# Attention with a conditioned layer norm: half of the softmax row sums go from a POOL and TensorE chain to ScalarE, ahead of the exponentials of each step

## The chip, the cores and the metric

The kernel runs on one core of a Trainium2 chip. The time is device microseconds (us) of one execution: the median of 3 runs, and beside it one profiled execution from which all rows come. Engines: PE is TensorE, DVE is VectorE, ACT is ScalarE, POOL is GpSimd, SP issues most DMAs. Each engine runs its own instructions in the order in which they are written; engines wait for each other by semaphores.

## What is computed

The input x is 4 x 1024 x 512 in float32. The reference, cut to what matters:

```python
h = gamma * ln + beta                              # layer norm, gain and bias from cond
qkv = (h @ Wqkv.T + bqkv).reshape(B, N, 16, 32, 3) # 16 heads of 32
energy = einsum('bhqd,bhkd->bhqk', q, k)
att = softmax(energy, axis=-1) / D ** 0.5
out = einsum('bhqk,bhkd->bhqd', att, v) ... @ Wp.T + bp
h1 = out + hidden
return gamma * norm(h1) + beta + h1                # the same norm once more
```

So there are 64 heads (4 batches x 16) of 1024 queries by 1024 keys. The softmax needs, for each query, the maximum of its energies and the sum of the exponentials.

## The kernel before

The program is written by hand, engine by engine, in a fixed order. After the weights are prepared and some tiles projected ahead (the lead, up to about 150 us), there are 16 iterations `i` of 4 heads `s` of 8 steps `k`. A *step* is the unit of the order on every engine.

For one head the energies are made twice. As A (queries on the partitions, 128 queries by 512 keys per matmul, `a_item`, L744, into one of two PSUM banks `ps_a` in turn): DVE takes the maximum of each half row (`ring_item`, L1237), then joins the two halves and negates (`max_negated`, L1254). The eight columns of maxima are turned on PE (`L738`), split in two parts by DVE (`ring_row`, L1244, L1246) and sent by DMA into two extra rows of `q_stack`. And as S^T (keys on the partitions, 128 keys by 512 queries, `turned_scores`, L758, into one of three banks `ps_st`): the extra rows subtract the maximum, so that ACT can take the exponential without a bias (`exps`, L1013) into a slab `p[k]` of 1024 queries.

From the slabs PE makes the output (`weighted`, L775, four column groups of 32 side by side, into `ps_o`) and the row sums: POOL adds slabs in pairs (`pair_add`, L1509), and PE multiplies each pair by a matrix of constants (`pair_sums`, L788, into `ps_s`). ACT copies `ps_o` (L988) and `ps_s` (L993) out.

What PE emits in step k is: `project("start")`, A item, S^T of step k+1 first half, `project("mid")`, A item, S^T of step k+1 second half, then in odd steps the pair sums and `weighted` for two slabs, then `project("end")`, and in step 4 the turn of the maxima. A belongs to the next head or the one after it. `project` is work of other tiles: query, key and value projections (L709, L656) in iterations 0 to 10, the output projection in the last head of iterations 4 to 14; all of it lies in even steps but for two transposes at the start of steps 0 and 1 of an iteration. Each S^T matmul waits (`ST_AFTER`) until the exponential that read the same `ps_st` bank, three S^T matmuls before, is done.

Of the kernel before, what the change touches and what calls it, by code (L numbers as in the profile page):

```python
# [44 lines left out]
PAIR_ADD_STEP = {0: 2, 2: 3, 4: 0, 6: 1}  # L45
# [18 lines left out]
def conditioned_attention(nc, x, cond, ln_g, ln_b, Wg, bg, Wb, bb, Wqkv, bqkv, Wp, bp, out):  # L64
# [33 lines left out]
    with ExitStack() as ctx:  # L98
# [8 lines left out]
        ps_a = ctx.enter_context(nc.psum_tensor("ps_a", [128, 2, 512], F32))  # L107
        ps_o = ctx.enter_context(nc.psum_tensor("ps_o", [128, 512], F32))
        ps_s = ctx.enter_context(nc.psum_tensor("ps_s", [128, 512], F32))
# [18 lines left out]
        half_max = sb("half_max", [128, 2, 16])  # L128
        neg_max = sb("neg_max", [128, 2, 8])
        max_rows = sb("max_rows", [8, 2, 2, 128], FR)  # L130
# [58 lines left out]
        a_used = sem("a_used")  # L189
        max_chain = sem("max_chain")  # L190
# [3 lines left out]
        pair_added = sem("pair_added")  # L194
# [102 lines left out]
        A_LEAD = 16 + 8 + 1  # L297

        def lead_item(k):

            return ([(0, q) for q in range(16)] + [(1, q) for q in range(4)] + [(0, 16)]
                    + [(1, q) for q in range(4, 8)])[k]

# [3 lines left out]
        LEAD_SPAN = {s + 2: (2 * s, 2 * s + 2) for s in range(9)} | {  # L307
            11: (18, 20), 12: (20, 21), 13: (21, 23), 14: (23, 25)}

        def ring_items(k):  # L310

            if k < 4:
                return [(2 * k, 1, 8 + 2 * k), (2 * k + 1, 1, 9 + 2 * k)]
            items = {4: [(8, 2, 0), (9, 2, 1), (10, 1, 16)], 5: [(11, 2, 2), (12, 2, 3)],
                     6: [(13, 2, 4), (14, 2, 5)], 7: [(15, 2, 6), (16, 2, 7)]}
            return items[k]

        def ring_uses(i, s, k, last):

            uses = []  # L320
            for pos, ahead, item in ring_items(k):
                if last and s + ahead > 3:
                    continue

                gone = 2 if last and s == 2 and item == 16 else 0
                uses.append((i + (s + ahead) // 4, (s + ahead) % 4, item,
                             A_LEAD + 17 * (4 * i + s) + pos - gone, (A_LEAD + 17 * s + pos) % 2))
            return uses
# [9 lines left out]
        W_BANK = [ps_st[:, 0, :], ps_st[:, 1, :], ps_st[:, 2, :], ps_s[:]]  # L338
        LEAD_BANK = W_BANK + [ps_st[:, 0, :], ps_st[:, 1, :], ps_w[:], ps_o[:]]
        LEAD_BEFORE = [4 - 8, 5 - 8, 2 - 8, 3 - 8, 0, 1, 6 - 8, 7 - 8]  # L340
# [11 lines left out]
        FIN_BANK = [ps_st[:, 0, :], ps_st[:, 1, :], ps_st[:, 2, :], ps_a[:, 0, :], ps_a[:, 1, :], ps_w[:], ps_s[:], ps_o[:]]  # L352
        RING_ALL = max(use[3] for s in range(4) for k in range(8) for use in ring_uses(LAST, s, k, True)) + 1
# [5 lines left out]
        def _(sp):  # L359
# [77 lines left out]
            def store_row(v, s):  # L437

                sp.wait_ge(max_chain, 3 * v + 3)
                for part in range(2):  # L440
                    sp.dma_start(q_stack[96 + part:97 + part, s, :].bitcast(F32),
                                 max_rows[:, s % 2, part, :].bitcast(F32)).then_inc(row_in[s % 2], 16)
# [9 lines left out]
            def store_sums(v, s):  # L452

                slot = s % 2
                sp.wait_ge(s_taken, v + 1)
# [56 lines left out]
            def store_fin(v, s):  # L512

                slot = s % 2
                sp.wait_ge(s_taken, v + 1)
# [42 lines left out]
            def iteration(i, tiles, norms, outs, first=False, last=False, gather=False):  # L558
                pair = i - FIRST_OUTS
                for s in range(4):  # L560
                    u = 4 * i + s
                    for k in range(8):
# [21 lines left out]
                        if k == 7 and last and s > 0:  # L584
                            store_fin(u - 1, (s + 3) % 4)
                        elif k == 7 and not (first and s == 0):
                            store_sums(u - 1, (s + 3) % 4)
# [61 lines left out]
        def _(pe):  # L649
# [80 lines left out]
            def a_item(g, s, item, m, parity):  # L730


                v = 4 * g + s
                need(pe, a_used, m - 1)
                if item == 16:

                    pe.wait_ge(max_chain, 3 * v + 1)
                    pe.transpose(ps_a[0:8, parity, 0:128], neg_max[:, s % 2, :], f_ident).then_inc(a_ready, 1)  # L738
                    return
                t, half = item // 2, item % 2  # L740
                if item == 0:

                    pe.wait_ge(qk_in[s], 96 * g + 96)
                pe.matmul(ps_a[:, parity, :], q_stack[0:96, s, t * 128:(t + 1) * 128],  # L744
                          k_stack[0:96, s, half * 512:(half + 1) * 512], start=True, stop=True).then_inc(a_ready, 1)

            def turned_scores(g, s, k, e):

                if k == 0 and e == 0:

                    pe.wait_ge(row_in[s % 2], 64 * g + 32 * (s // 2) + 32)
                    if isinstance(g, int) and (g, s) == (0, 0):

                        pe.wait_ge(ones_set, 1)
                        pe.wait_ge(tile_ev, 8 * (LEAD - 1) + 6 + PAIR_BEFORE)
# [847 lines left out]
```

## Time and profile before

| | |
|---|---|
| median of 3 runs | 1467.18 us (1466.33 to 1473.64) |
| the profiled execution | 1469.42 us, its span in the trace 1467.8 us |
| PE, matmuls busy | 1376.5 us (94%) |
| DVE, ACT, POOL busy | 918.7 (63%), 708.4 (48%), 1004.2 us (68%) |
| mean granted clock of TensorE | 0.977 of full |

Busy time is the union of an engine's instructions. A matmul's busy time covers its whole way through the array, so that matmuls that follow each other overlap in it; how fast PE goes is read from the distance of the starts. Work beside the bound costs nothing; a wait counts only where the engine that bounds the stretch waits.

### The profile page before, as it was taken

To read this page: it belongs to the slowest core of one execution; us is meant where nothing else is said; L and a number is where in the kernel's file an instruction comes from. 1 tells how busy PE (TensorE), PEld (TensorE's weight loads), DVE (VectorE), ACT (ScalarE), POOL (GpSimd) and SP (SyncE) were. 2 spreads that over 40 slices of the span, in tenths; PEclk is the share of its full clock that TensorE was granted. 3 is DMA by queue.
4 is the path that set the end of the run, shared out by engine and by line. 5 is a ranking of instruction groups with operands and counts; after the bars stand their busy time and mean duration, and the time that the engine had idled before them with its cause. 6 is when DMAs were issued, how large, how long until landed. Compare 5 with 4: busy or idle time off the path is not lost.

```text
span 1467.8 us, 35271 instructions
## 1 busy us (share of the span) xinstructions
PE 1376.5 (94%) x10884; PEld 906.9 (62%) x10884; DVE 918.7 (63%) x1634; ACT 708.4 (48%) x1371; POOL 1004.2 (68%) x763
## 2 busy tenths in 40 slices
PE   6898999999999999999999999999999989898994
PEld 4888666656565767666666767666555545544562
DVE  5345766666666666666666666666666666666525
ACT  4121455555555545555454545555454545454441
POOL 2443455656565778688786978776898777778935
PEclk9899999999999999999999999999999999999997
DMA  7567533333434444455354444435453323332221
GB/s 232 149 185 224 130 97 100 100 98 102 114 101 115 118 121 137 117 139 141 108 144 122 135 110 136 116 113 141 116 134 85 103 85 102 86 101 87 76 60 61
DMA packets 216697, 174.01 MB, mean 119 GB/s; under 512 B 105492, under 2 KB 186516, under 8 KB 216632
## 3 DMA queue, kind: packets, MB, share of 16 engines
q1 hardware_dynamic: 214456, 166.83, 42.4%
q0 software_dynamic: 1984, 6.29, 1.2%
q8 instruction: 35, 0.57, 0.2%
q14 instruction: 30, 0.25, 0.1%
q10 hardware_dynamic: 192, 0.07, 0.0%
HBM read 113.29 MB, written 58.51 MB: 117 GB/s over the span
## 4 chain that ended last, share of the span: by engine, by line
PE 60%; POOL 18%; issue 12%; POOLq 3%; DVE 3%; DMA 1%; ACT 1%; SPq 1%; DVEq 0%; ACTq 0%
PE ps_a L744 12%; PE ps_st L758 10%; PE ps_o L775 10%; POOL p L1509 9%; PE ps_w L709 7%; PE ps_w L656 7%; PE ps_s L788 6%; PE ps_st L709 3%; POOLq L1369 2%; DVE half_max L1237 1%; POOL y_t L1426 1%; POOL y_t L1424 1%; PE ps_w L822 1%; POOL oT_s L1400 1%; PE ps_s L709 1%
## 5 line engine op out<-in xcount | busy, mean ns | idle before, releaser
L1237 DVE TENSOR_REDUCE half_max<-ps_a 128x1 f32<-128x512 f32 x1024 | 670.1, 687 | 404.1 <-PE ps_a L744 403.6
L1013 ACT ACTIVATE p<-ps_st 128x512 f32<-128x512 f32 x1024 | 565.9, 597 | 458.8 <-PE ps_st L758 427.5
L1509 POOL TENSOR_TENSOR p<-p 128x1024 f32<-128x1024 f32 x248 | 591.0, 2386 | 265.9 <-PE ps_o L775 264.3
L744 PE MATMUL ps_a<-k_stack,q_stack 96*128 96x512 f32 x1024 | 449.7, 441 | 14.7 <-DVE half_max L1237 10.7
L758 PE MATMUL ps_st<-q_stack,k_stack 98*128 98x512 f32 x1024 | 409.8, 402 | 15.2 <-ACT p L1013 14.6
L744 PEld LDWEIGHTS ps_a<-k_stack,q_stack 96*128 96x128 f32 x1024 | 194.0, 190 | 186.3 <-issue 94.8
L775 PE MATMUL ps_o<-p,v_head 128*32 128x256 f32 x4096 | 273.4, 385 | 0.0
L758 PEld LDWEIGHTS ps_st<-q_stack,k_stack 98*128 98x128 f32 x1024 | 196.4, 192 | 49.2 <-ACT p L1013 28.2
L775 PEld LDWEIGHTS ps_o<-p,v_head 128*32 128x32 f32 x4096 | 134.5, 111 | 91.3 <-issue 5.3
L788 PE MATMUL ps_s<-p,root_s 128*32 128x256 f32 x1984 | 160.5, 395 | 11.1 <-POOL p L1509 9.7
L709 PEld LDWEIGHTS ps_w<-hT_s,wqkv_s 128*128 128x128 f32 x1056 | 144.3, 189 | 11.0
L709 PE MATMUL ps_w<-hT_s,wqkv_s 128*128 128x256 f32 x1056 | 148.5, 284 | 0.0
L788 PEld LDWEIGHTS ps_s<-p,root_s 128*32 128x32 f32 x1984 | 39.2, 108 | 101.5 <-issue 81.6
L656 PE MATMUL ps_w<-wqkv_s,hT_s 128*128 128x512 f32 x324 | 88.7, 399 | 0.0
L656 PE MATMUL ps_w<-wp_s,oT_s 128*128 128x512 f32 x288 | 79.6, 399 | 1.3 <-DVE h_t L1172 1.3
L656 PEld LDWEIGHTS ps_w<-wqkv_s,hT_s 128*128 128x128 f32 x324 | 60.1, 189 | 14.9
L656 PEld LDWEIGHTS ps_w<-wp_s,oT_s 128*128 128x128 f32 x288 | 53.5, 189 | 15.1 <-issue 1.7
L709 PE MATMUL ps_st<-hT_s,wqkv_s 128*128 128x256 f32 x360 | 49.1, 296 | 7.8 <-DVE hT_s L1136 7.8
L709 PEld LDWEIGHTS ps_st<-hT_s,wqkv_s 128*128 128x128 f32 x360 | 47.7, 202 | 9.5 <-DVE hT_s L1136 9.1
L1367 POOL TENSOR_TENSOR std_t<-mv_t,eps_s 128x1 f32<-128x1 f32 x32 | 6.0, 188 | 69.3 <-DVE mv_t L1096 69.3
L988 ACT ACTIVATE o_stage<-ps_o 128x256 f32<-128x256 f32 x63 | 24.2, 384 | 57.7 <-PE ps_o L775 57.7
L1387 POOL TENSOR_TENSOR h_tile<-h_tile,gq_s 128x512 f32<-128x512 f32 x32 | 41.1, 1283 | 15.0 <-DMA gq_s<-gain_bias_scratch 13.7
(167 smaller groups left out, 1004.3 us busy)
## 6 DMA issues: line engine op xcount, KB each, us to landing
qk_scratch<-qkT_s SPq DMA_DIRECT2D x108, 256.0 KB, 2.4
q_stack<-qk_scratch SPq DMA_DIRECT2D x192, 128.0 KB, 2.8
k_stack<-qk_scratch SPq DMA_DIRECT2D x192, 128.0 KB, 3.0
x_tile<-in_x SPq DMA_DIRECT2D x34, 256.0 KB, 5.0
gq_s<-gain_bias_scratch SPq DMA_DIRECT2D x16, 512.0 KB, 4.4
v_scratch<-v_parts SPq DMA_DIRECT2D x32, 256.0 KB, 3.3
v_head<-v_scratch SPq DMA_DIRECT2D x64, 128.0 KB, 2.1
att_scratch<-o_stage SPq DMA_DIRECT2D x240, 32.0 KB, 1.5
```

Source lines behind the costliest of these rows:

```text
L656: mm = pe.matmul(dst, left[:, lp, c, :], right[:, rp, c, :], start=(n == 0), stop=(n == 11))
L709: mm = pe.matmul(bank[:, part * 256:(part + 1) * 256], wqkv_s[:, lp, w, d, chunk * 128:(chunk + 1) * 128], hT_s[:, rp, d, :], start=(n == ...
L744: pe.matmul(ps_a[:, parity, :], q_stack[0:96, s, t * 128:(t + 1) * 128], k_stack[0:96, s, half * 512:(half + 1) * 512], start=True, stop=T ...
L758: pe.matmul(ps_st[:, ST_BANK[2 * k + e], :], k_stack[0:98, s, k * 128:(k + 1) * 128], q_stack[0:98, s, e * 512:(e + 1) * 512], start=True, ...
L775: mm = pe.matmul(ps_o[HD * e:HD * e + HD, 0:QW], v_head[:, s, k, :], p32[:, k, e * QW:(e + 1) * QW], start=(k == 0), stop=(k == 7))
L788: mm = pe.matmul(ps_s[HD * e:HD * e + HD, 0:QW], root_s[:], p32[:, 2 * j + 1, e * QW:(e + 1) * QW], start=(j == 0), stop=(j == 3))
L988: nc.scalar.activation(o_stage[:, s % 2, 0:QW], ps_o[:, 0:QW], ACT.Copy).then_inc(o_taken, 1)
L1013: nc.scalar.activation(p32[:, k, e * 512:(e + 1) * 512], ps_st[:, ST_BANK[2 * k + e], :], ACT.Exp).then_inc(exp_done, 1)
L1237: V.tensor_reduce(half_max[:, s % 2, item:item + 1], ps_a[:, parity, :], AX.X, ALU.max).then_inc(a_used, 1)
L1369: pool.drain()
L1387: G.tensor_tensor(h, h, gq_s[:, 0, :], ALU.mult).then_inc(ln_pool, 1)
L1509: G.tensor_tensor(p32[:, 2 * j + 1, :], p32[:, 2 * j, :], p32[:, 2 * j + 1, :], ALU.add).then_inc(pair_added, 1)
```

## The change

A gets a third bank. A *slab* of A is now 128 queries by all 1024 keys: keys 512 to 1023 in a bank of its own (`kept`, 0 or 2 in turn), keys 0 to 511 in bank 1, which all slabs share. DVE takes one negated maximum over both banks at once; `max_negated` is gone. ACT then runs the exponential over the kept bank in place, with the negated maximum as bias and the sum over the 512 keys accumulated into `col_sums` (`slab_sum`). That makes the row sums over keys 512 to 1023. In ACT's order `slab_sum` stands at the start of each step, ahead of the two `exps` of that step; in step k+1 it takes the slab that PE emits in step k. The row sums over keys 0 to 511 come from S^T slabs 0 to 3, which POOL adds in a chain of three (`slab_add`). Once per head, in step 1, PE joins both into the free half of `ps_o` (`row_sums`): `root_s` times the summed slab, and the broadcast `col_sums` times a scaled identity. `pair_sums`, the bank `ps_s` and its copy by ACT are gone; the copy of `ps_o` is 512 wide instead of 256 and waits for the row sums. In the last iteration PE no longer sums the slabs of the last two heads by itself.

```diff
-PAIR_ADD_STEP = {0: 2, 2: 3, 4: 0, 6: 1}
+SLAB_ADD_STEP = {4: 0, 6: 1, 7: 2}
...
+        def slab_of(i, s, k, last):
+            ahead, t = (1, 4 + k) if k < 4 else (2, k - 4)
...
+        def slab_banks(t):
+            return (0, 1) if t % 2 == 0 else (2, 1)
...
+            def a_half(g, s, t, half, slab, uses):
+                kept, shared = slab_banks(t)
+                if half:
+                    need(pe, a_summed, slab - 1)
...
+                else:
+                    need(pe, a_used, uses)
+                mm = pe.matmul(ps_a[:, kept if half else shared, :], q_stack[0:96, s, t * 128:(t + 1) * 128],
+                               k_stack[0:96, s, half * 512:(half + 1) * 512], start=True, stop=True)
+                if not half:
+                    mm.then_inc(a_ready, 1)
...
+            def turn(s, uses):
+                pe.wait_ge(a_used, uses)
+                pe.transpose(ps_a[0:8, 1, 0:128], neg_max[:, s % 2, :], f_ident).then_inc(a_ready, 1)
...
+            def row_sums(g, s):
...
+                pe.wait_ge(slab_added, 3 * v + 3)
+                pe.wait_ge(a_summed, 8 * v + 8)
+                for h in range(2):
...
+                    for e in range(4):
+                        pe.matmul(ps_o[HD * e:HD * e + HD, cols], root_s[:], p32[:, 3, e * QW + h * 128:e * QW + h * 128 + 128],
+                                  start=True, stop=False)
+                    for e in range(4):
+                        mm = pe.matmul(ps_o[HD * e:HD * e + HD, cols], col_sums[:, s, 2 * e + h:2 * e + h + 1].to_broadcast([128, HD]),
+                                       root_ident[:], start=False, stop=True)
...
                         project("start")
-                        for use in uses[:1]:
-                            a_item(*use)
+                        if slab:
+                            a_half(*slab, 1, number, uses)
...
                         project("mid")
-                        for use in uses[1:2]:
-                            a_item(*use)
+                        if slab:
+                            a_half(*slab, 0, number, uses)
...
+            def slab_sum(s, t, uses):
+                kept = slab_banks(t)[0]
+                act.wait_ge(a_used, uses)
+                nc.scalar.activation(ps_a[:, kept, :], ps_a[:, kept, :], ACT.Exp, bias=neg_max[:, s % 2, t:t + 1],
+                                     accum_out=col_sums[:, s, t:t + 1]).then_inc(a_summed, 1)
...
-                    exps(i, step, direct=last and s == 3)
+                    ahead, t = (1, 3 + k) if k < 5 else (2, k - 5)
+                    if not (last and s + ahead > 3):
+                        slab_sum((s + ahead) % 4, t, uses_before(i, s, k) - (1 if k == 5 else 0))
+                    exps(i, step)
...
-                V.tensor_reduce(half_max[:, s % 2, item:item + 1], ps_a[:, parity, :], AX.X, ALU.max).then_inc(a_used, 1)
...
+                V.tensor_reduce(neg_max[:, s % 2, t:t + 1], ps_a[:, low:low + 2, :].rearrange("p a n -> p (a n)"), AX.X, ALU.max,
+                                negate=True).then_inc(a_used, 1)
...
+            def slab_add(g, s, j):
+                if j < 2:
+                    pool.wait_ge(pv_done, 16 * g + 4 * s + j + 1)
+                if j > 0:
+                    pool.wait_ge(slab_added, 12 * g + 3 * s + j)
+                G.tensor_tensor(p32[:, j + 1, :], p32[:, j, :], p32[:, j + 1, :], ALU.add).then_inc(slab_added, 1)
```

ACT's order in steps 0 to 2 of the second head, before (`p` are the slabs of exponentials, `o_stage` the copy of the output):

```order
L1013 ACTIVATE p<-ps_st 128x512 [waits pair_added,st_ready]
L1013 ACTIVATE p<-ps_st 128x512 [waits st_ready]
L1013 ACTIVATE p<-ps_st 128x512 [waits sum_done,st_ready]
L1013 ACTIVATE p<-ps_st 128x512 [waits st_ready]
L1013 ACTIVATE p<-ps_st 128x512 [waits pair_added,st_ready]
L1013 ACTIVATE p<-ps_st 128x512 [waits st_ready]
L988 ACTIVATE o_stage<-ps_o 128x256 [waits pv_done]
```

The same place now:

```order
L981 ACTIVATE ps_a,col_sums<-ps_a,neg_max 128x512 [waits a_used]
L1005 ACTIVATE p<-ps_st 128x512 [waits slab_added,st_ready]
L1005 ACTIVATE p<-ps_st 128x512 [waits st_ready]
L981 ACTIVATE ps_a,col_sums<-ps_a,neg_max 128x512 [waits a_used]
L1005 ACTIVATE p<-ps_st 128x512 [waits slab_added,st_ready]
L1005 ACTIVATE p<-ps_st 128x512 [waits st_ready]
L981 ACTIVATE ps_a,col_sums<-ps_a,neg_max 128x512 [waits a_used]
L1005 ACTIVATE p<-ps_st 128x512 [waits slab_added,st_ready]
L1005 ACTIVATE p<-ps_st 128x512 [waits st_ready]
L975 ACTIVATE o_stage<-ps_o 128x512 [waits sum_done,pv_done]
```

Before, ACT waited only for S^T and for free slabs; now a wait for DVE's maximum (`a_used`) stands ahead of each pair of exponentials.

PE's order in step 1 of the same head, before:

```order
L744 MATMUL ps_a<-k_stack,q_stack 128x512 [waits a_used]
L758 MATMUL ps_st<-q_stack,k_stack 128x512 [waits exp_done]
L744 MATMUL ps_a<-k_stack,q_stack 128x512 [waits a_used]
L758 MATMUL ps_st<-q_stack,k_stack 128x512 [waits exp_done]
L788 MATMUL ps_s<-p,root_s 32x256 [waits pair_added]
L788 MATMUL ps_s<-p,root_s 32x256 x3
L775 MATMUL ps_o<-p,v_head 32x256 [waits exp_done]
L775 MATMUL ps_o<-p,v_head 32x256 x7
```

The same place now (L734 is the A half, L755 S^T, L772 `weighted`):

```order
L734 MATMUL ps_a<-k_stack,q_stack 128x512 [waits a_summed]
L755 MATMUL ps_st<-q_stack,k_stack 128x512 [waits exp_done]
L734 MATMUL ps_a<-k_stack,q_stack 128x512 [waits a_used]
L755 MATMUL ps_st<-q_stack,k_stack 128x512 [waits exp_done]
L772 MATMUL ps_o<-p,v_head 32x256 [waits exp_done]
L772 MATMUL ps_o<-p,v_head 32x256 x7
L788 MATMUL ps_o<-p,root_s 32x128 [waits a_summed,slab_added,root_set]
L788 MATMUL ps_o<-p,root_s 32x128 x3
L791 MATMUL ps_o<-root_ident,col_sums 32x128 x4
L788 MATMUL ps_o<-p,root_s 32x128 x4
L791 MATMUL ps_o<-root_ident,col_sums 32x128 x4
```

The A and S^T matmuls keep their places; the sums leave steps 3, 5 and 7 and stand once, behind `weighted`, in step 1.

## Rows read from the trace of the kernel before

**Rows 1.** The page: busy us of each engine, share of the span, instructions.
```profile
PE 1376.5 (94%) x10884; PEld 906.9 (62%) x10884; DVE 918.7 (63%) x1634; ACT 708.4 (48%) x1371; POOL 1004.2 (68%) x763
```

**Rows 2.** Timeline, steps 4 to 6 of a head: start, duration, engine, line.
```profile
401.63 0.27 PE L738 MATMUL ps_a<-ident,neg_max 128*8 128x128 f32 x1
...
402.46 0.40 PE L744 MATMUL ps_a<-k_stack,q_stack 96*128 96x512 f32 x1
...
402.93 0.40 PE L744 MATMUL ps_a<-k_stack,q_stack 96*128 96x512 f32 x1
...
403.16 0.40 PE L758 MATMUL ps_st<-q_stack,k_stack 98*128 98x512 f32 x1
403.49 0.64 PE L788 MATMUL ps_s<-p,root_s 128*32 128x256 f32 x8
403.95 1.05 PE L775 MATMUL ps_o<-p,v_head 128*32 128x256 f32 x16
...
404.93 0.50 PE L744 MATMUL ps_a<-k_stack,q_stack 96*128 96x512 f32 x1
...
405.46 0.69 DVE L1237 TENSOR_REDUCE half_max<-ps_a 128x1 f32<-128x512 f32 x1 [0.42 <-PE ps_a L744]
```

**Rows 3.** Timeline, A in step 2 of the next head, and its turn.
```profile
414.76 0.50 PE L744 MATMUL ps_a<-k_stack,q_stack 96*128 96x512 f32 x1
...
416.07 0.40 PE L744 MATMUL ps_a<-k_stack,q_stack 96*128 96x512 f32 x1
...
421.47 0.27 PE L738 MATMUL ps_a<-ident,neg_max 128*8 128x128 f32 x1
```

**Rows 4.** Groups by form: busy us, mean ns, then idle time before them.
```profile
L1237 DVE TENSOR_REDUCE half_max<-ps_a 128x1 f32<-128x512 f32 x1024 | 670.1, 687 | 404.1 <-PE ps_a L744 403.6
...
L1013 ACT ACTIVATE p<-ps_st 128x512 f32<-128x512 f32 x1024 | 565.9, 597 | 458.8 <-PE ps_st L758 427.5 <-POOL p L1509 20.8 <-PE ps_s L800 2.8
...
L971 ACT ACTIVATE qkT_s<-ps_w,bqk_s 128x256 fp32r<-128x256 f32 x88 | 36.9, 470 | 14.5 <-PE ps_w L709 11.7
...
L988 ACT ACTIVATE o_stage<-ps_o 128x256 f32<-128x256 f32 x63 | 24.2, 384 | 57.7 <-PE ps_o L775 57.7
...
L1244 DVE CAST max_rows<-ps_a 8x128 fp32r<-8x128 f32 x64 | 17.8, 278 | 13.5 <-PE ps_a L738 13.5
...
L954 ACT ACTIVATE condT<-ps_w 128x16 f32<-128x16 f32 x1 | 0.2, 205 | 0.0
```

**Rows 5.** Timeline, an S^T matmul that waits for an exponential.
```profile
713.31 1.08 ACT L1013 ACTIVATE p<-ps_st 128x512 f32<-128x512 f32 x2
...
713.95 0.49 PE L758 MATMUL ps_st<-q_stack,k_stack 98*128 98x512 f32 x1 [0.48 <-ACT p L1013]
```

**Rows 6.** Timeline, iterations 11 to 14: turns of four heads.
```profile
1069.82 0.27 PE L738 MATMUL ps_a<-ident,neg_max 128*8 128x128 f32 x1 [0.17 <-DVE half_max L1237]
...
1086.42 0.28 PE L738 MATMUL ps_a<-ident,neg_max 128*8 128x128 f32 x1
...
1216.95 0.27 PE L738 MATMUL ps_a<-ident,neg_max 128*8 128x128 f32 x1 [0.17 <-DVE half_max L1237]
...
1292.12 0.27 PE L738 MATMUL ps_a<-ident,neg_max 128*8 128x128 f32 x1 [0.17 <-DVE half_max L1237]
```

**Rows 7.** Timeline, the A matmul after the turn of 1216.95.
```profile
1218.05 0.51 PE L744 MATMUL ps_a<-k_stack,q_stack 96*128 96x512 f32 x1
```

**Rows 8.** Stretches: length, busy per engine, then granted clock, DMA share, GB/s.
```profile
1276.00:1280.00 4.00, 1.75 (x26) 0.69 (x25) 0.95 (x2) 1.08 (x2) 3.97 (x3) 0.98 0.78 206
1280.00:1284.00 4.00, 4.00 (x14) 2.42 (x8) 2.31 (x4) 1.77 (x3) 3.29 (x2) 0.50 0.21 56
...
1260.00:1264.00 4.00, 3.25 (x24) 1.56 (x20) 3.53 (x7) 1.92 (x4) 3.25 (x4) 1.00 0.88 249
```

**Rows 9.** Timeline, an odd step behind a wait for POOL.
```profile
1204.64 1.04 PE L788 MATMUL ps_s<-p,root_s 128*32 128x256 f32 x8 [2.25 <-POOL p L1509]
...
1207.32 0.80 PE L744 MATMUL ps_a<-k_stack,q_stack 96*128 96x512 f32 x1
```

More of the change, by code:

```diff
@@ L834, in _ @@
             for step in range(LEAD_STEPS):
-                for m in range(*LEAD_SPAN.get(step, (0, 0))):
-                    v, item = lead_item(m)
-                    a_item(0, v, item, m, m % 2)
+                for use in LEAD_USES.get(step, ()):
+                    if use == "turn":
+                        turn(0, LEAD_TURN)
+                    else:
+                        for half in (1, 0):
+                            a_half(0, use // 8, use % 8, half, use, lead_count(use))
                 if step in LEAD_STAGE:
@@ L847, in iteration @@
                         step = 8 * s + k
-                        uses = ring_uses(i, s, k, last)
+                        slab = slab_of(i, s, k, last)
+                        number = LEAD_SLABS + 8 * (4 * i + s) + k
+                        uses = uses_before(i, s, k)
                         def project(at):
@@ L879, in iteration @@
                         project("mid")
-                        for use in uses[1:2]:
-                            a_item(*use)
+                        if slab:
+                            a_half(*slab, 0, number, uses)
                         if after:
                             turned_scores(*after, 1)
-                        if last:
-                            for use in uses[2:]:
-                                a_item(*use)
+                        if last and k == 4 and s < 3:
+                            turn((s + 1) % 4, uses + (1 if slab else 0))
                         before = (i - (s == 0), (s - 1) % 4)
@@ L904, in iteration @@
                                     weighted(*before, j + 8)
+                            if k == 1 and behind:
+                                row_sums(*before)
                         project("end")
-                        if not last:
-                            for use in uses[2:]:
-                                a_item(*use)
+                        if not last and k == 4:
+                            turn((s + 1) % 4, uses + 1)
                         project("last")
@@ L1285, in iteration @@
                         step = 8 * s + k
[L1286 to L1296 removed]
+                        slab = slab_of(i, s, k, last)
+                        uses = uses_before(i, s, k)
                         fill = TAKEN_AT.get(step)
```

231 lines of the change are left out of this document (85 added, 146 removed).

## The prediction

> **What bounds the kernel now.** I read the page first, then the timeline of two heads in the middle, then the groups by form, and last the stretches with the granted clock. The page gives PE 94% busy [rows 1], but that share alone sets no bound, since a matmul's 0.40 us overlaps the next. So look at the distance of the starts: in step 5 the second A matmul and the second S^T matmul start 0.23 us apart [rows 2], and nothing waits. From the turn of the maxima of one head to that of the next is 421.47 - 401.63 = 19.84 us [rows 2, 3]; PE goes through its list without a stop, and ACT waits 427.5 us of the span for S^T [rows 4]. PE is the bound in heads that carry projections. In iterations 11 to 14 heads without projections take 1086.42 - 1069.82 = 16.60 us [rows 6], with short waits for DVE.
>
> I call the four matmuls of a step A1, S0, A0, S1 (A1 fills the kept bank, A0 the shared one). Today S1 waits for an exponential that needs only an earlier S^T, so it is never late in these rows.
>
> **What the change takes from PE.** Four pair sums a head go, each 403.95 - 403.49 = 0.46 us [rows 2]. `row_sums` comes: 16 matmuls of 128 columns, as many columns as the 8 of 256 in `weighted`, which take 404.93 - 403.95 = 0.98 us [rows 2]. By the rate of the pair sums (half the columns in 0.46) it would be 0.92; if the doubled number of weight loads decides, 1.96. I take 0.98, the row of the same columns. PE thus loses 4 x 0.46 - 0.98 = 0.86 us of work a head.
>
> **What it puts in its place: a chain through four engines.** In step k PE emits A1, S0, A0 of slab k and then S1. ACT's step k+1 begins with the slab sum of slab k, and only behind it stand the two exponentials of that step. S1 of PE's step k+1 fills the bank that the first of these exponentials reads. So S1 in step k+1 cannot start before: A0 of step k ends, DVE takes the maximum, ACT does the slab sum, ACT does one exponential. Queued behind S1 on PE are `weighted` and the next A, and for that A again DVE and ACT wait: it is a loop that closes every two steps. Its terms:
>
> - A0 from start to end 0.40; to DVE's start 0.03 (404.93 + 0.50 against 405.46) [rows 2].
> - DVE's maximum over 1024: 687 ns at 512 and 278 ns at 128 columns give 1.065 ns a column, so 0.687 + 0.545 = 1.23 us [rows 4].
> - DVE to ACT: 0.05, taken near the 0.03 above and the 0.04 of ACT to PE below.
> - The slab sum: an exponential of 512 is 0.597; a bias read from memory adds 0.470 - 0.384 = 0.086 (256 columns with one and without) [rows 4]; 0.68. The accumulator is not in the trace: it costs nothing, or one more short instruction, 0.205 for the shortest of ACT [rows 4]. Two exponentials in 1.08 instead of 1.19 [rows 5] let the next start 0.11 early. Ends 0.57 and 0.89; no row is nearer to either, so I take the middle, 0.74.
> - The exponential 0.60 [rows 4], and to PE 0.04 (713.31 + 0.60 against 713.95) [rows 5].
>
> Sum from A0's start to S1's: 0.40 + 0.03 + 1.23 + 0.05 + 0.74 + 0.60 + 0.04 = 3.09 us, between 2.92 and 3.24. Without a wait PE would be there, in an even step k without projections behind S1, after some 1.2 us (five starts), and with half a projection (0.74, below) after 1.9: it will stand still.
>
> From S1 in an odd step to A0 of the next step: a weight load that could not run ahead 0.10 (0.50 against 0.40 busy), to the column groups 403.49 - 403.16 = 0.33, `weighted` 0.98, then A1 to A0 402.93 - 402.46 = 0.47 plus 0.10 for the same reason [rows 2]; together 1.98. Half a projection in between, in step 2 and 6: 416.07 - 414.76 = 1.31 against 0.57, so 0.74 [rows 3].
>
> **The four loops of a head,** A0 to A0:
>
> - step 2 to 4: 3.09 + 1.98 = 5.07.
> - step 6 to 0: S1 of step 7 opens the next head, and its bank is read by the second exponential of step 7, so 1.08 - 0.60 = 0.48 more [rows 5]: 5.55.
> - step 0 to 2: `row_sums` stands behind `weighted`: 5.07 + 0.98 + 0.74 = 6.79 (6.05 without projection).
> - step 4 to 6: the turn now uses the shared bank, so it waits for the maximum of slab 4: 0.40 + 0.03 + 1.23 + 0.05 + 0.10 = 1.81 after A0. From the turn to the next S1 is (402.46 - 401.63) + 0.47 + 0.23 = 1.53 [rows 2]: 3.34, later than the chain. Then 0.33 + 0.98 + 0.57 + 0.74: 5.96. Without projection A0 waits 1218.05 - 1216.95 = 1.10 for DVE's two row copies [rows 6, 7]: 1.81 + 1.10 + 0.23 + 1.88 = 5.02.
>
> A head with projections: 5.07 + 5.55 + 6.79 + 5.96 = 23.37 against 19.84, 3.53 more. A head without: 5.07 + 5.55 + 6.05 + 5.02 = 21.69 against 16.60, 5.09 more. What is moved besides lies beside this: the 512-wide copy of `ps_o` replaces two of 256 on ACT, which has over 2 us of slack in step 2, since `row_sums` holds PE then; POOL has three adds instead of four, wanted a head later; DVE's maximum over 1024 is cheaper than two over 512 (1.23 against 1.37). The turn's DMA into `q_stack` keeps two steps.
>
> **The sum.** Iterations 0 to 3 have three heads with projections and one without: 3 x 3.53 + 5.09 = 15.7, times 4 is 63. Iterations 4 to 10, four heads with: 14.1 x 7 = 99. Iterations 11 to 14, three heads without and one with, 3 x 21.69 + 23.37 = 88.4, against (1292.12 - 1069.82) / 3 = 74.1 with the waits for POOL that are in it [rows 6]: 14.3 x 4 = 57. Iteration 15 computes A only in its first half: 5. At the end the last head's sums wait for POOL's chain: 3. These two are guesses. Together 227: a span of 1467.8 + 227 = 1695.
>
> The clock comes on top. In 1280 to 1284 the granted clock is 0.50, that is 1.2 of 2.4 GHz, after PE was busy 1.75 of the 4 us before; after 3.25 of 4 busy around 1260 it is full [rows 8]. The odd step behind a 2.25 us wait took 1207.32 - 1204.64 = 2.68 from the sums to the next A, against 404.93 - 403.49 = 1.44 [rows 2, 9]: 1.24 more. The new waits of 1.2 to 1.9 us lie between these two cases. I take one such step in each of the 19 heads without projections and in the start of 11 iterations: 30 x 1.24 = 37. Span 1732; the execution stands 1469.42 - 1467.8 = 1.6 above its span, so 1734, say 1735 us. The profiled execution is 2 us above the median of before, which changes nothing at this size.
>
> **Rivals.** *The chain is hidden, and PE's shorter list decides* (faster): the condition is that S1 finds its exponential done, so chain below 1.2 to 1.9 us. For it speaks that ACT is busy 48% and DVE 63% [rows 1]. Against it: 1.23 + 0.60 + 0.60 alone are 2.43. Then 62 heads x 0.86 = 53 less: 1416. Chance 0.03.
>
> *Only heads without projections pay*, since ACT gains enough behind projections: 4 x 5.09 + 57 + 8 - 44 x 0.86 = 47 more, 1516. Against it: half a projection gives 0.74, the gap is 1.2. Chance 0.05; 0.02 more for a case in which both cancel.
>
> *The clock falls in most loops* (far slower): PE stops in every loop, four times a head. At 1.24 in each of the 4 loops of 19 heads and once in the other 45: 121 x 1.24 = 150, so 1695 + 150 + 1.6 = 1847. For it: the 0.50 row; against it: 3.25 busy of 4 kept the full clock [rows 8]. Chance 0.18. The Trainium skill, "TensorE: Matmul & The Clock Gate", section "A second HAM failure mode: psum-queue depth-cycling", says that short idles of PE between groups of matmuls, as PSUM banks are cycled, make the clock swing between its levels. By that rule this rival would hold, at 1847; the rows bear it out for an idle of 2.25 us, none shows it for the new lengths.
>
> **How the numbers follow.** My forecast has 0.72. Its low end: the accumulator free (3 loops x 60 heads x 0.17 = 31 less), no fall of the clock (37 less): 1666. Its high end: 0.15 more in these loops (27), half of the extra for weight loads (30): 1791. The range reaches to the clock rival and a little below the low end: 1650 to 1840. Within 0.5%, about what a measurement of this kernel tells from no change, lies almost nothing: faster 0.03, same 0.02, slower 0.95.
>
> **What would show it.** Right: PE's idle before S^T (L755), released by ACT, 1 us and more in most odd steps; a head near 23 us with projections and 21.7 without; ACT waiting for DVE's maximum ahead of the slab sum. The slab sum's own row gives its price, the two rows of `row_sums` theirs. Wrong: no idle there, heads of 19 us or less, or PE waiting for POOL's adds instead.

## The result, and the profile after

The changed kernel takes 1773.63 us (median of 4 runs, 1769.16 to 1777.43) against 1467.39 us for the kernel before (4 runs as well) on the same chip: a ratio of 1.2075 [1.2026, 1.2124]. The forecast was 1735, the range 1650 to 1840. The profiled execution has a span of 1775.2 us at a mean granted clock of 0.904 (before: 1467.8 and 0.977).

From the page of the kernel after, busy us of each engine with its share of the span, and then the chain that ended last, by engine; it answers to [rows 1]:

```profile
PE 1498.5 (84%) x10820; PEld 949.8 (54%) x10820; DVE 871.0 (49%) x1059; ACT 1027.1 (58%) x2335; POOL 871.7 (49%) x707
...
PE 59%; DVE 17%; ACT 11%; issue 7%; POOL 1%; DMA 1%; ACTq 1%; DVEq 1%; SPq 1%; POOLq 0%
```

No engine is busier than 84%, and DVE and ACT together hold 28% of the chain: what bounds the kernel is a chain through several engines. The groups by form of the kernel after (busy us, mean ns, then idle time ahead of them and what ended it) answer to [rows 4]:

```profile
L1237 DVE TENSOR_REDUCE neg_max<-ps_a 128x1 f32<-128x1024 f32 x512 | 626.6, 1224 | 708.2 <-PE ps_a L734 708.1
L1005 ACT ACTIVATE p<-ps_st 128x512 f32<-128x512 f32 x1024 | 553.2, 597 | 12.1 <-PE ps_st L755 12.0
...
L755 PE MATMUL ps_st<-q_stack,k_stack 98*128 98x512 f32 x1024 | 463.6, 454 | 166.8 <-ACT p L1005 166.5
L981 ACT ACTIVATE ps_a<-ps_a,neg_max 128x512 f32<-128x512 f32 x512 | 339.8, 664 | 525.0 <-DVE neg_max L1237 522.0
...
L981 ACT ACTIVATION_READ_ACCUMULATOR ps_a<-ps_a,neg_max 128x1 f32 x512 | 100.7, 197 | 0.0
```

The waits of PE in the kernel before, to compare with (S^T, A and the turn of the maxima):

```profile
L758 PE MATMUL ps_st<-q_stack,k_stack 98*128 98x512 f32 x1024 | 409.8, 402 | 15.2 <-ACT p L1013 14.6
...
L744 PE MATMUL ps_a<-k_stack,q_stack 96*128 96x512 f32 x1024 | 449.7, 441 | 14.7 <-DVE half_max L1237 10.7 <-DVEq L1249 0.5
...
L738 PE MATMUL ps_a<-ident,neg_max 128*8 128x128 f32 x64 | 17.4, 271 | 2.5 <-DVE half_max L1237 2.3
```

ACT's idle time ahead of the exponentials, 458.8 us before and nearly all of it for S^T, is 12.1. It waits 525.0 us ahead of the slab sum, for DVE's maximum, and PE waits 166.5 us ahead of S^T (L755) for the exponential behind it, where it waited 14.6 us before. One loop in the timeline of the kernel after, from A0 of one step to the A behind `row_sums` (start, duration, engine, line; idle time before in brackets):

```profile
700.55 0.40 PE L734 MATMUL ps_a<-k_stack,q_stack 96*128 96x512 f32 x1
...
700.98 1.23 DVE L1237 TENSOR_REDUCE neg_max<-ps_a 128x1 f32<-128x1024 f32 x1 [0.84 <-PE ps_a L734]
...
702.24 0.66 ACT L981 ACTIVATE ps_a<-ps_a,neg_max 128x512 f32<-128x512 f32 x1 [1.37 <-DVE neg_max L1237]
...
702.83 0.19 ACT L981 ACTIVATION_READ_ACCUMULATOR ps_a<-ps_a,neg_max 128x1 f32 x1
...
702.92 1.08 ACT L1005 ACTIVATE p<-ps_st 128x512 f32<-128x512 f32 x2
...
703.56 0.50 PE L755 MATMUL ps_st<-q_stack,k_stack 98*128 98x512 f32 x1 [0.28 <-ACT p L1005]
703.99 1.07 PE L772 MATMUL ps_o<-p,v_head 128*32 128x256 f32 x16
...
704.88 0.40 PE L788 MATMUL ps_o<-p,root_s 128*32 128x128 f32 x8
...
705.86 0.50 PE L734 MATMUL ps_a<-k_stack,q_stack 96*128 96x512 f32 x1
```

From A0 to S1 are 703.56 - 700.55 = 3.01 us, the forecast 3.09. Each link starts 0.02 to 0.04 us behind the end of the one before.

**Where the 307 us went.** The matmul that turns the maxima stands once in each head (L738 before, L742 after), so the distances of its starts in the timeline are the lengths of the heads. Taken over all 64, in us a head (each figure is a mean, so many heads in brackets):

| | with projections (29) | without, iterations 0 to 3 (4) | with the start of iterations 1 to 11 (11) | iterations 11 to 14 and the start behind (16) |
|---|---|---|---|---|
| before | 19.81 | 17.48 | 21.77 | 18.41 |
| after | 22.97 | 25.06 | 28.23 | 25.61 |
| difference in all | +92 | +30 | +71 | +115 |

These make 308; the lead and iteration 15 add 4 each, and what follows the last turn is 9 shorter, which gives the 307.

Heads with projections that hold no start of an iteration keep the full clock: in none of the 29 does a group of `weighted` run slowly, its matmuls starting 46 ns apart. Of the 64 groups in the 16 heads of the last column, 25 run at about 87 ns throughout, and so do 15 of the 44 in the 11 heads with a start, which carry projections too, and 4 of the 16 in the four heads of iterations 0 to 3. The stretch view (length, busy time of PE, PEld, DVE, ACT, POOL, then the granted clock, DMA share, GB/s) of the kernel after:

```profile
1270.00:1310.00 40.00, 32.10 (x162) 16.47 (x162) 15.81 (x16) 20.98 (x48) 21.84 (x13) 0.67 0.39 102
...
700.00:740.00 40.00, 35.79 (x280) 22.29 (x277) 20.87 (x24) 25.59 (x58) 17.77 (x15) 1.00 0.38 91
```

### The profile page after: what moved, and what is told of

The parts are those of the page before. It is cut to its first block, busy times and chain, and to the rows that moved or that the text cites. A ratio compares the mean times of both kernels' runs of the same rounds, so it can differ in the third digit from the quotient of the medians.

```text
span 1775.2 us, 35384 instructions
## 1 busy us (share of the span) xinstructions
PE 1498.5 (84%) x10820; PEld 949.8 (54%) x10820; DVE 871.0 (49%) x1059; ACT 1027.1 (58%) x2335; POOL 871.7 (49%) x707
## 4 chain that ended last, share of the span: by engine, by line
PE 59%; DVE 17%; ACT 11%; issue 7%; POOL 1%; DMA 1%; ACTq 1%; DVEq 1%; SPq 1%; POOLq 0%
PE ps_o L772 17%; DVE neg_max L1237 15%; PE ps_a L734 13%; PE ps_st L755 12%; ACT p L1005 7%; PE ps_w L703 5%; ACT ps_a L981 3%; PE ps_w L650 3%; PE ps_st L703 3%; PE ps_o L788 2%; PE ps_o L791 2%; DVEq L1095 1%; PE ps_a L742 1%; PE ps_w L813 1%; PE ps_w L692 1%
## 5 line engine op out<-in xcount | busy, mean ns | idle before, releaser
L1237 DVE TENSOR_REDUCE neg_max<-ps_a 128x1 f32<-128x1024 f32 x512 | 626.6, 1224 | 708.2 <-PE ps_a L734 708.1
L1492 POOL TENSOR_TENSOR p<-p 128x1024 f32<-128x1024 f32 x192 | 455.1, 2370 | 694.0 <-PE ps_o L772 689.0
L981 ACT ACTIVATE ps_a<-ps_a,neg_max 128x512 f32<-128x512 f32 x512 | 339.8, 664 | 525.0 <-DVE neg_max L1237 522.0
L755 PE MATMUL ps_st<-q_stack,k_stack 98*128 98x512 f32 x1024 | 463.6, 454 | 166.8 <-ACT p L1005 166.5
L1005 ACT ACTIVATE p<-ps_st 128x512 f32<-128x512 f32 x1024 | 553.2, 597 | 12.1 <-PE ps_st L755 12.0
L734 PE MATMUL ps_a<-k_stack,q_stack 96*128 96x512 f32 x1024 | 478.4, 469 | 37.0 <-DVE neg_max L1237 29.9
L755 PEld LDWEIGHTS ps_st<-q_stack,k_stack 98*128 98x128 f32 x1024 | 211.8, 207 | 296.0 <-ACT p L1005 278.4
L734 PEld LDWEIGHTS ps_a<-k_stack,q_stack 96*128 96x128 f32 x1024 | 209.2, 205 | 214.2 <-issue 75.6
L772 PE MATMUL ps_o<-p,v_head 128*32 128x256 f32 x4096 | 323.5, 441 | 0.0
L772 PEld LDWEIGHTS ps_o<-p,v_head 128*32 128x32 f32 x4096 | 116.9, 119 | 136.5 <-issue 70.7
L981 ACT ACTIVATION_READ_ACCUMULATOR ps_a<-ps_a,neg_max 128x1 f32 x512 | 100.7, 197 | 0.0
L788 PE MATMUL ps_o<-p,root_s 128*32 128x128 f32 x1024 | 60.4, 313 | 0.4 <-POOL p L1492 0.4
L791 PE MATMUL ps_o<-root_ident,col_sums 128*32 128x128 f32 x1024 | 59.4, 308 | 0.0
L975 ACT ACTIVATE o_stage<-ps_o 128x512 f32<-128x512 f32 x63 | 38.1, 604 | 32.9 <-PE ps_o L791 29.7
L1144 DVE SCALAR_TENSOR_TENSOR qkT_s<-ps_w,bqk_s,qkT_s 128x256 fp32r<-128x256 f32 x98 | 42.9, 479 | 25.9 <-ACT qkT_s L957 25.9
```

The lines of the kernel that those rows point to most:

```text
L734: mm = pe.matmul(ps_a[:, kept if half else shared, :], q_stack[0:96, s, t * 128:(t + 1) * 128], k_stack[0:96, s, half * 512:(half + 1) * 5 ...
L755: pe.matmul(ps_st[:, ST_BANK[2 * k + e], :], k_stack[0:98, s, k * 128:(k + 1) * 128], q_stack[0:98, s, e * 512:(e + 1) * 512], start=True, ...
L772: mm = pe.matmul(ps_o[HD * e:HD * e + HD, 0:QW], v_head[:, s, k, :], p32[:, k, e * QW:(e + 1) * QW], start=(k == 0), stop=(k == 7))
L788: pe.matmul(ps_o[HD * e:HD * e + HD, cols], root_s[:], p32[:, 3, e * QW + h * 128:e * QW + h * 128 + 128], start=True, stop=False)
L791: mm = pe.matmul(ps_o[HD * e:HD * e + HD, cols], col_sums[:, s, 2 * e + h:2 * e + h + 1].to_broadcast([128, HD]), root_ident[:], start=Fal ...
L981: nc.scalar.activation(ps_a[:, kept, :], ps_a[:, kept, :], ACT.Exp, bias=neg_max[:, s % 2, t:t + 1], accum_out=col_sums[:, s, t:t + 1]).th ...
```

## The experiments

All are edits of the kernel after unless said otherwise. Ratios are to the kernel before on the same chip.

**e1_behind: the slab sum behind the exponentials of its step.**

```diff
-                    slab_sum(...)
                     exps(i, step)
+                    slab_sum(...)
```

> Only the place of the slab sum changes: it stands behind the two exponentials of its step on ACT, with the same work everywhere. Theory (the loop through DVE's maximum and the slab sum ahead of the exponentials sets the time): S1 no longer waits for the maximum, PE decides again, a head with projections takes 19.84 - 0.86 plus some 0.6 for the turn behind the maximum of slab 4, so near 19.6 us; in all about 1465 us, between 1430 and 1490. Rival 1 (the added 340 + 101 us of ACT work or the other parts of the change cost the time, wherever the slab sum stands): within 2% of the changed kernel, 1740 to 1790. Rival 2 (half and half, the shared bank and the turn cost much themselves): 1520 to 1650.

Measured: 1503.28 us, 1.0204 [1.0184, 1.0223], just above the expected range. 270 of the 306 us are gone with one line moved. Groups of PE in this kernel:

```profile
L734 PE MATMUL ps_a<-k_stack,q_stack 96*128 96x512 f32 x1024 | 462.1, 453 | 53.2 <-DVE neg_max L1237 38.7 <-DVEq L1250 7.1 <-ACT ps_a L981 6.4
L755 PE MATMUL ps_st<-q_stack,k_stack 98*128 98x512 f32 x1024 | 414.7, 407 | 8.4 <-ACT p L1005 7.6 <-DMA q_stack<-max_rows 0.7
...
L742 PE MATMUL ps_a<-ident,neg_max 128*8 128x128 f32 x64 | 17.5, 273 | 36.5 <-DVE neg_max L1237 36.5
```

The wait of S^T for the exponential went from 166.5 to 7.6 us. What is left over the kernel before is a second wait, of A and of the turn for DVE's maximum: 75 us, where the same groups of the kernel before have 10.7 and 2.3. PE is busy 1353.0 us, 24 less than before, and 62 - 24 = 38 is about the 36 by which the spans differ (1503.8 and 1467.8). e5 and e6 take this up. The loop 4 to 6, which goes through the turn, takes 5.85 us in heads with projections here and in the kernel after, so the move opened the other three loops and not this one.

**e4_later: the slab sum ahead, but of the slab emitted two steps earlier instead of one.**

```diff
-                    ahead, t = (1, 3 + k) if k < 5 else (2, k - 5)
+                    ahead, t = (1, 2 + k) if k < 6 else (2, k - 6)
```

> The slab sum stays ahead of the exponentials, but each step takes the slab that PE emitted two steps earlier instead of one. Theory: the maximum is then always done when ACT comes to it, the loop is open, and the time is that of the kernel with the slab sum behind the exponentials, within 15 us, 1450 to 1500. Rival (the 0.75 us of ACT that stand ahead of each pair of exponentials delay S1 by themselves, whatever they wait for): 0.75 a loop, three loops a head stay, so some 100 us or more above the kernel with the slab sum behind.

Measured: 1548.45 us, 1.0527 [1.0487, 1.0566]: 45 above e1_behind, between the two expectations. Heads with projections take 19.88 us, as in e1_behind (19.87); the difference sits in the heads with an iteration's start, 26.47 against 23.03 us, 11 x 3.44 = 38. There ACT waits for the transposed rows of the next tile, with the slab sum behind that wait, and PE's A (A1, which fills the kept bank) waits for the slab sum. Timeline of e4_later at such a start:

```profile
843.46 0.60 ACT L950 ACTIVATE hT_s<-ps_w 128x512 fp32r<-128x512 f32 x1 [3.73 <-PE ps_w L692]
843.96 0.66 ACT L981 ACTIVATE ps_a<-ps_a,neg_max 128x512 f32<-128x512 f32 x1
...
844.78 0.51 PE L734 MATMUL ps_a<-k_stack,q_stack 96*128 96x512 f32 x1 [1.36 <-ACT ps_a L981]
```

**e9_later_split: e4_later, and the slab sum also ahead of that wait (steps 0 and 1).**

```diff
-                    if fill in (0, 1):
-                        tile_high(i + LEAD, fill)
                     ...slab_sum(...)
+                    if fill in (0, 1):
+                        tile_high(i + LEAD, fill)
                     exps(i, step)
```

> The kernel of e4_later (slab sum ahead of the exponentials, of the slab two steps back), with the same exchange in steps 0 and 1. Of the 45 us by which e4_later is longer than e1_behind, 38 lie in the 11 heads that hold the start of an iteration (26.5 against 23.0 us each): A1 waits there 1.4 us, twice, for a slab sum that stands behind ACT's wait for the transposed rows. Theory: with the slab sum ahead of that wait these 38 us go: 1505 to 1520, as e1_behind. Rival: the slab sum is in the way of the exponentials, whatever stands ahead of it: 1540 to 1550.

Measured: 1501.93 us, 1.0216 [1.0185, 1.0246], 3 below the expected range and as fast as e1_behind. The starts take 22.67 us. So a slab sum that stands first in each step costs no more than one that stands last, once what it needs is two steps old: it is the distance to what is waited for that decides, not the work put ahead.

**e3_short: the slab sum over 256 of the 512 keys.**

```diff
-activation(ps_a[:, kept, :], ps_a[:, kept, :], ...
+activation(ps_a[:, kept, 0:256], ps_a[:, kept, 0:256], ...
```

> The slab sum covers 256 of its 512 keys (the other 256 are left out of the row sums), nothing else changes. Theory: the slab sum lies in the loop; 256 columns fewer are 0.597 - 0.384 = 0.21 us, in three loops of 60 heads: 38 us faster than the changed kernel, between 25 and 60 with what the clock gives back. Rival (the slab sum is beside the path, DVE's maximum or PE decide): no difference, within 8 us.

Measured: 1710.49 us, 1.1625 [1.1577, 1.1673]; 63 less than the kernel after, 3 more than expected at most. The slab sum of e3_short:

```profile
L981 ACT ACTIVATE ps_a<-ps_a,neg_max 128x256 f32<-128x256 f32 x512 | 230.3, 450 | 564.7 <-DVE neg_max L1237 563.6
```

664 - 450 = 214 ns shorter, and a head with projections is 22.97 - 22.33 = 0.64 us shorter: 3 x 0.214. Loop by loop it is 0.21 in each of 6 to 0, 0 to 2 and 2 to 4 (means 5.50, 6.60 and 5.01 become 5.29, 6.38 and 4.80), and nothing in 4 to 6 (5.85 and 5.86). So it is three loops of four, as in the prediction, where the loop 4 to 6 is set by the turn and not by the slab sum.

**e7_half_max_ahead: DVE's maximum over the 512 columns of the shared bank alone.**

```diff
-tensor_reduce(..., ps_a[:, low:low + 2, :].rearrange("p a n -> p (a n)"), ...
+tensor_reduce(..., ps_a[:, slab_banks(t)[1], :], ...
```

> The changed kernel, slab sum ahead of the exponentials as it is, with DVE's maximum over the 512 columns of the shared bank alone (half of the keys are left out of the maximum). One term of the chain A0 to S1 falls from 1.23 to 0.69 us. Theory: the loop is closed in every two steps, so the 0.54 us come back in each of four loops of some 62 heads: 4 x 62 x 0.54 = 134 us less than 1774, 1640, and with a higher clock behind shorter waits down to 1600: 1600 to 1660. Rival: the exponentials are late because ACT has too much to do in a step, not because of the chain through DVE: 1750 to 1775.

Measured: 1577.08 us, 1.076 [1.072, 1.0799]; below the expected range. Heads with projections take 20.94 us, 2.03 less, and 4 x 0.54 = 2.16 was expected. Three loops give back 0.52 to 0.53 each, the loop 4 to 6 only 0.36: what DVE's maximum costs is paid in full in three loops and in part in the fourth. The rest came from heads in which the clock rose as well (iterations 11 to 14: 25.61 to 20.81 us; mean clock 0.904 to 0.962).

**e2_filled: idle PE time filled.** In odd steps of the heads s = 0 to 2 of iterations 11 to 14 PE gets three matmuls of 512 columns ahead of A0 and three behind it, all ahead of S1, whose result is not used.

```diff
+                            for n in range(3):
+                                pe.matmul(ps_w[:], wp_s[:, 0, 0, 0:128], wp_s[:, 0, 1, :], start=True, stop=True)
...
+                        fill_up(s, k)
                         if slab:
                             a_half(*slab, 0, number, uses)
+                        fill_up(s, k)
```

> The changed kernel, and in heads 0 to 2 of iterations 11 to 14, where PE waits without projections, six more matmuls of 512 columns (unused, into the bank of the projections) in each odd step, three ahead of A0 and three behind it, 1.4 us of work inside waits of 1.8 and 1.3 us. Theory (in these heads the granted clock falls to half because PE stands still too much, and that is what the forecast lacked): with more work the clock stays full there, the heads go from 24 to 28 us to about 21.5, and the kernel gets faster by 30 to 55 us, near 1730. Rival (the heads are long for another reason, a wait that is longer than worked out): no gain, or up to 10 us slower.

Measured: 1727.62 us, 1.1722 [1.1699, 1.1746]: 46 us faster with more work on PE. All of it is in iterations 11 to 14 (25.61 to 22.74 us a head, 16 heads: 46). The same stretch in e2_filled:

```profile
1270.00:1310.00 40.00, 36.42 (x292) 22.53 (x280) 18.26 (x18) 26.88 (x62) 27.86 (x17) 1.00 0.46 116
```

The granted clock is 1.00 where it was 0.67. The chain is as long as it was; the unused matmuls fill part of PE's waits in it. They cost something themselves, in the loop 4 to 6 through the turn. From A0 of step 4 to A0 of step 6, with PE at the full clock, first in the kernel after, then in e2_filled:

```profile
1246.29 0.40 PE L734 MATMUL ps_a<-k_stack,q_stack 96*128 96x512 f32 x1
...
1251.36 0.40 PE L734 MATMUL ps_a<-k_stack,q_stack 96*128 96x512 f32 x1
```

```profile
1271.19 0.40 PE L734 MATMUL ps_a<-k_stack,q_stack 96*128 96x512 f32 x1
...
1277.08 0.39 PE L734 MATMUL ps_a<-k_stack,q_stack 96*128 96x512 f32 x1
```

That is 5.07 against 5.89 us, so the 46 us are less than what the low clock costs.

**e5_turn: e1_behind with the turn one step earlier,** behind `weighted` of step 3.

```diff
-                        if not last and k == 4:
+                        if k == 3 and not (last and s == 3):
                             turn((s + 1) % 4, uses + 1)
```

> Order of e1_behind, with the turn of the maxima one step earlier (behind `weighted` of step 3, ahead of A0 of step 4, instead of behind the first half of step 4's projection). In e1_behind PE stands still 36.5 us ahead of the turn and 38.7 us ahead of A, both for DVE's maximum; in the kernel before 2.3 and 10.7. Theory: these 62 us, less 23 us of work that PE no longer has, are the 36 us by which that kernel is longer than the one before. Then the earlier turn, which finds the maximum of slab 3 nearly done (1.5 us of other work behind A0 of step 3), takes some 1.4 us from each of the 19 heads without projections and little from the others: near 1475 us (1460 to 1490), with the idle time ahead of the turn at 15 us or less. Rival: the lower granted clock alone makes the difference, and the place of the turn does nothing: 1498 to 1508.

Measured: 1503.7 us, 1.0247 [1.0214, 1.0279]: no gain, so this expectation failed. The time is in the range of the rival, but for another reason, as e6 shows. The wait moved and for the most part did not go. A and the turn in e5_turn:

```profile
L734 PE MATMUL ps_a<-k_stack,q_stack 96*128 96x512 f32 x1024 | 460.7, 451 | 72.4 <-DVE neg_max L1235 48.2 <-DVEq L1248 19.9 <-ACT ps_a L979 3.4
...
L742 PE MATMUL ps_a<-ident,neg_max 128*8 128x128 f32 x64 | 17.5, 273 | 5.2
```

36.5 us ahead of the turn became 5.2, but A now waits 72.4 instead of 53.2. Heads with projections became 0.33 us longer, those of iterations 11 to 14 0.80 shorter. A, the turn and the next A follow each other in one bank, in any order.

**e6_half_max: e1_behind with the maximum over the shared bank alone** (the edit of e7).

> Order of e1_behind, with DVE's maximum taken over the 512 columns of the shared bank alone (half of the keys are left out of the maximum that is subtracted; all are still in the exponentials and in the sums). DVE's maximum is then 0.69 us instead of 1.23, and nothing else changes. Theory: the shared bank comes free 0.54 us earlier, which ends nearly all of the 75 us that PE waits for DVE ahead of A and the turn in e1_behind; PE's shorter list then decides, and the time falls below that of the kernel before: near 1440 us (1420 to 1460). Rival: the clock or PE's new matmuls of `row_sums` make the 36 us: 1490 to 1508.

Measured: 1414.79 us, 0.9645 [0.9621, 0.967]: faster than both kernels, 5 below the expected range. Its busy times, from the page:

```profile
PE 1314.8 (93%) x10820; PEld 895.7 (64%) x10820; DVE 596.2 (42%) x1059; ACT 1025.7 (73%) x2335; POOL 875.5 (62%) x707
```

A and the turn in its groups:

```profile
L734 PE MATMUL ps_a<-k_stack,q_stack 96*128 96x512 f32 x1024 | 445.8, 437 | 20.7 <-DVEq L1249 7.0 <-DVE neg_max L1236 5.0 <-ACT ps_a L981 4.5
...
L742 PE MATMUL ps_a<-ident,neg_max 128*8 128x128 f32 x64 | 17.4, 272 | 9.9 <-DVE neg_max L1236 9.9
```

The waits for DVE fell from 75 to 15 us, so DVE's hold on the shared bank was the rest of e1_behind's loss. A head with projections now takes 18.97 us, 0.84 less than before; my count of PE's shorter list was 0.86. It is no drop-in version: what is subtracted is no longer the maximum of the row, and with other inputs an exponential could overflow.

**e8_split_behind, e10_straight, e11_straight_half: the start of an iteration.** e8 makes the exchange of e9 in the kernel after; e10 writes ACT's iterations out instead of looping (e11 does so on e6_half_max):

```diff
-            with act.Fori(FIRST_OUTS, LAST_TILES - 1) as i:
+            for i in range(FIRST_OUTS, LAST_TILES - 1):
```

> The changed kernel, and in steps 0 and 1 of an iteration ACT's `tile_high` (the copy of the transposed rows of the next tile) stands behind the slab sum instead of ahead of it. In the changed kernel the heads that hold the start of an iteration (11 of them with a tile) take 28.2 us against 21.8 before, 6.5 more, where I had counted 4.8; ACT there waits some 3 us for those rows with the slab sum and both exponentials queued behind. Theory: two slab sums of 0.7 us leave the chain at each start, so 11 x 1.4 = 15 us less than 1774: near 1758 (1745 to 1768). Rival: the wait for the rows ends last in any order, so nothing changes: 1769 to 1778.

> The changed kernel, with the iterations of ACT's program written out one behind the other instead of in loops; the order and the waits are the same. In the heads that hold the start of an iteration (28.2 us against 21.8 before) ACT stands still 3.2 us at 841.8 us of the span, and 3.5 us in e8_split_behind, released by nothing that the profile shows; the slab sum and both exponentials stand behind. Theory: that is the return of ACT's loop to its head, which the kernel before spends in a wait for PE; without the loop 1 to 3 us a start come off the chain: 11 x 1 to 11 x 3, so 1740 to 1763 us. Rival: the time is the fetching of code or a wait of another kind, and stays: 1768 to 1785.

> The kernel of e6_half_max (maximum over half of the keys, slab sum behind the exponentials) with ACT's iterations written out likewise. There ACT waits 2.4 us for PE's transposed rows at the start of an iteration in any case, so the return of the loop is covered: 1408 to 1420 us, no change. Rival: the return is on the path there too: 11 x 1 to 11 x 3 less, 1382 to 1404.

Measured: 1779.19 (1.2113 [1.2078, 1.2149]), 1779.25 (1.2112 [1.207, 1.2154]) and 1416.18 us (0.9637 [0.9603, 0.9672]): no gain in any, as the rivals had it for e8 (1 us above its range) and e10, and the theory for e11, where the start is covered by PE. The starts fell by 0.4 us in e8 (27.84) and 0.8 in e10 (27.40), less than I counted, and iterations 11 to 14 were longer by as much (25.61 to 25.86 and 26.40; why was not tried). PE's transposes of the next tile and ACT's idle time at a start in the timeline of the kernel after:

```profile
843.24 0.66 PE L692 MATMUL ps_w<-ident,h_tile 128*128 128x128 f32 x4
...
844.99 0.60 ACT L950 ACTIVATE hT_s<-ps_w 128x512 fp32r<-128x512 f32 x1 [3.23 <-issue]
```

Of the 3.23 us, 2.14 pass before the transposes end (843.24 + 0.66 = 843.90) and 1.09 behind. At the five returns of ACT's loop over iterations 4 to 9 it begins 0.98 to 1.69 us behind the transposes, at the starts of iterations 1 to 4 and 10 only 0.04.

The same in e8, where the slab sum is now the first to stand there:

```profile
839.12 0.66 ACT L981 ACTIVATE ps_a<-ps_a,neg_max 128x512 f32<-128x512 f32 x1 [3.45 <-issue]
```

And in e10, without the loop:

```profile
842.04 0.60 ACT L950 ACTIVATE hT_s<-ps_w 128x512 fp32r<-128x512 f32 x1 [2.18 <-PE ps_w L692]
```

So the standstill and the wait for PE's rows run side by side, and the longer one ends the wait: e8 takes the rows away and 3.45 us of standstill stay; e10 takes the standstill away, ACT begins 0.04 us behind the transposes at every start, and 2.18 us of wait for the rows stay. Both edits together were not tried.

## Why the prediction held, and what in it was off

**The mechanism held.** S1 waits for an exponential behind a slab sum behind DVE's maximum, and the loop closes every two steps: e1_behind and e9_later_split open it in three of the four loops of a head, and 270 us go; in the fourth the turn's own wait for DVE stays, as forecast. The four loops between the heads of 690.92 and 736.80 measured 5.02 (forecast 5.07), 5.51 (5.55), 6.59 (6.79) and 5.82 (5.96); a head with projections 22.97 for 23.37. Two of its signs were off in size. PE's idle time ahead of S^T is 0.70 us in the mean, not "1 us and more": 239 waits make the 166.5 us. Heads without projections took 25 us, not 21.7; that is the clock, below.

**The terms of the chain held.** DVE's maximum 1224 ns for 1.23. From the slab sum's start to the next exponential 702.92 - 702.24 = 0.68 us, inside the bounds 0.57 to 0.89 and 0.06 under the 0.74 that I took (their middle is 0.73). `row_sums` 705.86 - 704.88 = 0.98, as the row of the same number of columns said.

**The clock term was mis-sized.** I took "one such step in each of the 19 heads without projections and in the start of 11 iterations: 30 x 1.24 = 37". In iterations 11 to 14 that is 12 heads and 15 us. e2_filled gives 46 us back there, 2.9 in each of 16 heads, and its unused matmuls cost some 10 of their own (12 x 0.82). PE falls back in more than one step of a head. The timeline of the kernel after there:

```profile
1272.61 0.27 PE L742 MATMUL ps_a<-ident,neg_max 128*8 128x128 f32 x1 [1.08 <-DVE neg_max L1237]
...
1274.35 1.91 PE L772 MATMUL ps_o<-p,v_head 128*32 128x256 f32 x16
...
1280.94 0.55 PE L755 MATMUL ps_st<-q_stack,k_stack 98*128 98x512 f32 x1 [1.29 <-ACT p L1005]
1281.42 1.93 PE L772 MATMUL ps_o<-p,v_head 128*32 128x256 f32 x16
...
1287.91 1.83 PE L772 MATMUL ps_o<-p,v_head 128*32 128x256 f32 x16
```

`weighted` takes 1.83 to 1.93 us instead of 1.07: 1.2 GHz, three times in this head, each behind waits of PE. What the chain costs there without the clock can be put together from loops that ran at the full clock in the kernel after: 5.07, 5.50, 5.88 and 5.01 us, with 6.60 for 5.88 in the heads with the output projection, as in other heads with projections, and 6.19 for 5.07 in the heads that hold a start. By this estimate the 16 heads are 351 us, 56 longer than before (16 x 18.41 = 295); the forecast had 57. The rest of the 115 us, 59, is the clock, four times what I took.

**The start of an iteration was under-counted:** 28.23 - 21.77 = 6.46 us, forecast 3.53 + 1.24. At one start of the kernel after:

```profile
846.79 0.50 PE L755 MATMUL ps_st<-q_stack,k_stack 98*128 98x512 f32 x1 [2.20 <-ACT p L1005]
...
849.57 0.79 PE L755 MATMUL ps_st<-q_stack,k_stack 98*128 98x512 f32 x1 [0.69 <-ACT p L1005]
850.30 1.94 PE L772 MATMUL ps_o<-p,v_head 128*32 128x256 f32 x16
...
853.87 0.80 PE L734 MATMUL ps_a<-k_stack,q_stack 96*128 96x512 f32 x1
```

From S1 to A are 853.87 - 849.57 = 4.30 us, against 705.86 - 703.56 = 2.30 at the full clock: 2.0 for the clock. The 2.20 us ahead of the S1 of 846.79 come from ACT's idle time ahead of the copy of the next tile's rows (844.99): 2.14 us for PE's transposes and 1.09 of standstill behind them. I had left both out, and read [rows 5] too lightly: the S^T of 713.95, late by 0.48 us, stands at such a start in the kernel before, although I wrote that S1 is never late there.

**The two guesses were wrong in sign.** For iteration 15 and the end I added 8 us; together they are 5 shorter (4 longer, then 9 shorter). Why the end is shorter was not tried. This and the 10 us by which heads with projections were over-counted cover part of what the clock (44 us in iterations 11 to 14) and the starts (11 x 1.69 = 19) took beyond the forecast: that the total came within 39 us is in part luck.

**The rivals.** A hidden chain was shown false by the 166.5 us, but its price was right: e6_half_max reaches the length of PE's shorter list. That only heads without projections pay is false: heads with them grew by 3.16 us each, 92 in all (and its 57 us hold four of them at 3.53, so its price should be 14 us lower). The clock in most loops was half true, and its 1847 us too high: heads with projections stop in every loop and stay at 1.00; heads without them and heads with the start of an iteration fall. The Trainium skill ("TensorE: Matmul & The Clock Gate", "A second HAM failure mode: psum-queue depth-cycling") lets short idles between groups of matmuls swing the clock: the trace agrees for the stretch of 1270 to 1310 us at 0.67 (waits of 0.2 to 1.3 us) and disagrees for that of 700 to 740 at 1.00 (0.3 to 1.0).

## What to carry to other kernels

Before new work is put ahead of old work on an engine with spare time, follow what it waits for: if that comes from the step just emitted, and the old work releases the engine that emits it, a loop is closed whose full length is paid each time round. One more step between producer and consumer, or a place behind the old work, opened it here. A length per unit of work, taken from one marker that stands in each (here the turn), shows at once which units an edit reaches.

## What the runs showed of the hardware beyond that

An accumulated sum on ACT is two records, the ACTIVATE of 664 ns and an ACTIVATION_READ_ACCUMULATOR of 197 ns that overlaps its neighbours; what the next instruction sees is 0.68 us. Matmuls whose result nobody uses made a kernel 46 us faster: with part of PE's waits filled the granted clock stayed at 1.00. At the five returns of ACT's loop over iterations 4 to 9 ACT stood still 3.1 to 3.8 us, the last 1.0 to 1.7 of them released by nothing that the profile shows; written out (e10) they are gone. What the standstill is was not tried, and the loops over iterations 1 to 3 and 11 to 14 show none. In the kernel before ACT waits 3.2 us for PE at the same places and begins 0.04 us behind the transposes.
